# Second pass of a two-pass graph kernel: the order in which VectorE fills the tile buffers

### What is the reference?

```python
# layer 0
e = jnp.concatenate([u, i], axis=0)          # u, i: scaled x @ W + x
h = adj @ (adj.T @ e)
out = layernorm(h) * ln_gamma + ln_beta + res
x = _layernorm(x + out)
# layer 1 (Wt is adj)
h = jnp.tanh(jnp.concatenate([X, tcol], axis=1) @ W1 + b1)
u_intra = h @ W2 + b2
XB = X @ B.T
u_comm = Wt @ XB - jnp.sum(Wt, axis=1, keepdims=True) * XB
x = _layernorm(x + u_intra + u_comm)
```

### What does the change do?

`TURNS` is rewritten: VectorE turns part 0 of piece 0, part 0 of piece 1, part 1 of piece 0, part 1 of piece 1, and so on. Before, it turned parts 0 to 2 of piece 0, then parts 0 to 2 of piece 1, then part 3 of both. The loads, the slots, the buffers, the matmuls and the turns themselves stay as they are; the two waits that count turns look their number up in the same list.

```diff
 TBUF = 3
 
-TURNS = [(h, 0) for h in range(TBUF)] + [(h, 1) for h in range(TBUF)] + [(h, c) for h in range(TBUF, TPG) for c in range(PIECES)]
+TURNS = [(h, c) for h in range(TPG) for c in range(PIECES)]
 FIRST = 4
```

### What does the profiler show before the change?

The page is one execution under the profiler, slowest core; times in us unless marked ns, Lnnn a source line. Parts: engine busy times, 40 slices in busy tenths (PEclk is TensorE's granted clock), DMA queues, the critical chain, the costliest instruction groups (busy, mean ns, idle before and its releaser), DMA issues.

```text
span 911.2 us, 16561 instructions
## 1 busy us (share of the span) xinstructions
PE 811.1 (89%) x6502; PEld 566.2 (62%) x6502; DVE 435.0 (48%) x497; ACT 195.0 (21%) x378; POOL 417.4 (46%) x646
## 2 busy tenths in 40 slices
PE   1889999999999999999999999996878787877875
PEld 1666677777677777777677667773545454545543
DVE  0233233333323333324233376257877777778782
ACT  1223223223232222223223234310010000101010
POOL 7545444443444452634444054223464645455432
PEclk9999999999999999999999999858888887979797
DMA  8999999999999999999999132168999999999970
GB/s 212 298 299 269 294 315 298 299 297 299 310 286 307 304 303 298 307 299 304 290 312 301 32 116 102 69 228 308 359 359 365 340 386 347 373 348 371 352 249 6
DMA packets 132087, 255.44 MB, mean 280 GB/s; under 512 B 50028, under 2 KB 50132, under 8 KB 132052
## 3 DMA queue, kind: packets, MB, share of 16 engines
q0 software_dynamic: 64768, 136.75, 47.8%
q1 hardware_dynamic: 65840, 112.91, 38.0%
q10 hardware_dynamic: 1444, 5.30, 1.6%
HBM read 253.21 MB, written 1.31 MB: 279 GB/s over the span
## 4 chain that ended last, share of the span: by engine, by line
PE 84%; DVE 7%; DMA 5%; ACT 1%; issue 1%; ACTq 1%; POOL 0%; SPq 0%; POOLq 0%; DVEq 0%
PE ps L967 23%; PE ps L806 20%; PE ps L835 19%; PE ps L791 12%; DVE tt L748 6%; DMA raw<-in_adj_dram 3%; PE ps L817 2%; DMA X<-in_x_dram 2%; PE ps L945 1%; PE ps L773 1%; PE ps L899 1%; PE ps L904 1%; PE ps L912 1%; PE ps L881 1%; ACTq L251 1%
## 5 line engine op out<-in xcount | busy, mean ns | idle before, releaser
L263 POOL DMA_DIRECT2D rawq<-in_adj_dram x320 | 225.9, 714 | 227.7 <-DVE VT L612 221.1
L967 PE MATMUL ps<-tt,Zm 128*64 128x256 f32 x1600 | 224.3, 446 | 62.5 <-DVE tt L748 61.6
L748 DVE STREAM_TRANSPOSE tt<-raw 128x1280 f32<-128x1280 f32 x160 | 230.9, 1487 | 77.9 <-PE ps L967 66.4
L967 PEld LDWEIGHTS ps<-tt,Zm 128*64 128x64 f32 x1600 | 141.4, 162 | 137.8 <-issue 89.8
L806 PE MATMUL ps<-raw,E 128*64 128x256 f32 x1600 | 191.9, 385 | 0.0
L401 ACT COPY AT<-ps 128x1024 f32<-128x1024 f32 x120 | 115.6, 1015 | 287.2 <-PE ps L835 286.8
L806 PEld LDWEIGHTS ps<-raw,E 128*64 128x64 f32 x1600 | 114.7, 139 | 58.4 <-issue 3.3
L619 DVE TENSOR_TENSOR hT<-hT,ps 128x512 f32<-128x512 f32 x60 | 41.2, 687 | 182.0 <-PE ps L835 182.0
L791 PE MATMUL ps<-ident,raw 128*128 128x128 f32 x960 | 117.9, 276 | 0.0
L791 PEld LDWEIGHTS ps<-ident,raw 128*128 128x128 f32 x960 | 103.7, 141 | 21.2 <-issue 20.8
L835 PE MATMUL ps<-AT,y 128*64 128x256 f32 x960 | 116.8, 385 | 0.0
(11 more groups left out here) (85 smaller groups left out, 384.1 us busy)
## 6 DMA issues: line engine op xcount, KB each, us to landing
raw<-in_adj_dram SPq DMA_DIRECT2D x100, 1024.0 KB, 7.4
raw<-in_adj_dram POOLq DMA_DIRECT2D x144, 640.0 KB, 10.8
rawq<-in_adj_dram POOLq DMA_DIRECT2D x320, 128.0 KB, 5.6
raw<-in_adj_dram SPq DMA_DIRECT2D x8, 640.0 KB
raw<-in_adj_dram ACTq DMA_DIRECT2D x8, 640.0 KB
out_dram<-X SPq DMA_DIRECT2D x20, 64.0 KB, 4.4
X<-in_x_dram SPq DMA_DIRECT2D x1, 512.0 KB, 9.7
X<-in_x_dram SPq DMA_DIRECT2D x1, 384.0 KB, 17.4
```

The costliest lines, as they stand in the source:

```text
L263: eng.dma_start(rawq[q * BLK:(q + 1) * BLK, slot, :, :], src).then_inc(rawq_in[slot], 16)
L748: dve.transpose(tt[:, v % TBUF, :, rows].rearrange("p j (b r) -> p j b r", r=BLK), blocks).then_inc(tt_made, 1)
L967: ins = pe.matmul(acc(m)[half:half + D, :], Zm[:, k, :], tt[:, v % TBUF, i, :], start=(k < 2), stop=(k >= SETS - 2))
```

### How fast was the old version?

| what | value |
|---|---|
| median of 3 runs | 913.98 us (912.64 to 917.59) |
| the profiled execution's own time, its span | 912.9 us, 911.2 us |
| busy in the span: TensorE matmul, VectorE, GpSimd, ScalarE | 811.1, 435.0, 417.4, 195.0 us |
| second pass, matmuls of line 967 (1600) | 224.3 us busy, 62.5 us idle before them |
| second pass, turns of line 748 (160) | 230.9 us busy, 77.9 us idle before them |
| waits of line 967 for VectorE's turns | 61.6 us |
| waits of line 748 for TensorE, for transfers | 66.4 us, 11.1 us |
| DMA over the span | 255.44 MB, mean 280 GB/s |

### Faster or slower?

The edit saved 3.1% of the run time.

The kernel took 885.31 us (median of 4 runs, 884.24 to 886.64) against 913.31 us before (median of 4, 911.81 to 917.59): the ratio is 0.9686, 95% interval 0.9656 to 0.9716. The profiled execution took 886.64 us, its span is 884.9 us.

What follows compares the result with a forecast made beforehand. Transfers were to bind the new order: 17 x (14.75 - 13.3) = 25 us saved, about 1 us lost early, a few gained at the end, some lost while the queue fills, net 28 us: 886 us, range 877 to 903.

Steps and rivals of the forecast that it cites:

- The circle: Second pass, old order: VectorE and TensorE wait for each other, TensorE 3.13 us in most groups; a group averages 14.75 us.
- The new limit: Second pass, new order: transfers bind, 5.24 MB a group at 395 to 405 GB/s, 13.0 to 13.3 us.
- the queue would no longer run dry: Second-pass DMA: with three further pieces under way the queue should stay filled, unlike at 172 GB/s between 768 and 770 us.
- 17 groups at 25 us: Second pass: 17 groups falling from 14.75 to 13.3 us each save 25 us.
- about 1 us lost at the start: First two groups: the second piece is wanted at turn two, not four, costing about 1 us.
- a few gained at the end: End of the kernel: the last pieces land sooner, gaining a few us more.
- the slow matmuls: Old order's second pass: TensorE restarts at 1.2 GHz; groups take 14.4 us or, with more slow matmuls, 15.7.
- The rival: Second pass: shorter, more frequent pauses hold TensorE at 1.2 GHz, groups some 17.8 us, time 965 us; slower: 0.04.
- 8.5 us for two buffers: TensorE in the second pass: 20 matmul pairs take about 8.5 us at 1.2 GHz.
- restarts at the 1.2 GHz level: Old order's second pass: after standing 3.13 us in most groups, TensorE restarts at 1.2 GHz, 0.50 granted.

### Why was the prediction right?

The main cause of the gain: before, a circle of waits between VectorE and TensorE, with the slow clock that came with it, held a group of the second pass at 14.8 us, more than the 13.3 us that its loads need. A turn is VectorE's transpose of one part of a piece; TensorE needs the turns of both pieces for a part. With three buffers and three turns of the first piece ahead, the third turn waited for TensorE's last read of the group before, and TensorE waited for the turn behind it, 3.1 us in most groups; around its restart the clock fell to the 1.2 GHz level for part of the group. The new order opens this circle, and the loads, at 398 GB/s and 13.3 us a group, set the pace: 885.3 us against 913.3.

**The circle, and not the loads, bound the old order.** This was read from the trace, and the runs show it. With half of the loads left out, the old order took 910.8 us against 913.3; the new order with the same loads left out took 843.9 us. With two of the eight turns swapped, so that TensorE's first buffer no longer stood behind the wait for its last read, the old order took 887.0 us.

**The new limit was named and sized rightly.** The prediction took a group as 5.24 MB at 395 to 405 GB/s, 13.0 to 13.3 us (405 GB/s gives 12.9), and said that the queue would no longer run dry. Between 660 and 850 us the DMA moved 398 GB/s (362 before), and nine groups on end took 13.34 us each; over the last 18 groups the mean is 13.4. Slots came free at the seventh and eighth turn, and three further pieces could be under way, in the old order too, so these do not explain the difference: the queue ran dry before because a group took longer than its loads. The median time from issue to landing of the loads by GpSimd's queue grew from 10.8 to 12.8 us, a sign of a queue that waits for the engines and not the engines for it; before and then after:

```profile
raw<-in_adj_dram POOLq DMA_DIRECT2D x144, 640.0 KB, 10.8
raw<-in_adj_dram POOLq DMA_DIRECT2D x144, 640.0 KB, 12.8
```

The Trainium skill, page "DMA: Bandwidth & Descriptors", section "Where 436 GB/s comes from", says that about 358 GB/s of HBM per core bind such loads; an estimate from that page's figure is 14.6 us a group and a change worth next to nothing, and the measured 398 decides against it. The Trainium skill, page "HBM Reference", section "Specifications (TRN2)", gives about 425 GB/s for a core that streams alone, and this case lies nearer to that.

**The sum.** The medians differ by 28.0 us, the spans of the two profiled executions by 26.3; only the 26.3 can be followed in traces. The prediction put 17 groups at 25 us, about 1 us lost at the start, a few gained at the end, and 28 us net. In the traces the last 18 groups, from the end of the second one's turns (629.9 us before, about 631.6 after) to the last turn's end (896.1 and 872.4), took 266.2 and 240.8 us, so 25.4 less. The first two groups ended 1.7 us later: the second group's second piece landed 0.9 us later in this execution (621.8 against 620.9), and seven turns of the group stood behind it in place of five. From the last turn to the end were 15.1 us before and 12.5 after: TensorE had two buffers left to read behind the last turn (4.54 us), having run slow just before, and now has one (2.38 us). That is 2.6 us. 25.4 - 1.7 + 2.6 = 26.3. The prediction put the gain at the end down to loads that land sooner; these are in the 25.4, and what the end itself gave was TensorE's shorter tail. That the forecast of 28 us met the medians so closely is in part luck: its terms for the start and the end were rough, with no rows for the end, and the traces give 26.3.

**What the prediction left unseparated.** It counted the slow matmuls into the old group but not what they alone were worth. With 12 matmuls on constant data put into TensorE's pause in each group, the granted clock stood at 1.00 from 660 to 850 us and the unchanged order took 886.4 us, as fast as the change within the spread of the runs. With half the loads left out as well, the circle took 12.7 us a group. So of the old 14.75 us, 12.7 are waits and work at full clock, already below the 13.3 us of the loads, and the other 2 us are the slower clock. The pause alone would have cost next to nothing here; the pause with the clock that came with it cost 1.4 us a group. The low stretch also tells the two lengths of a group in the old order apart. It lasted about twice as long in groups of 15.7 us (first row) as in those of 14.4 us (second row; 0.50 is the granted clock):

```profile
754.60:761.40 6.80, 5.93 (x28) 3.75 (x30) 4.86 (x4) 0.00 (x0) 2.36 (x4) 0.50 1.01 376
771.80:775.10 3.30, 3.30 (x18) 2.32 (x16) 1.98 (x2) 0.00 (x0) 0.83 (x2) 0.50 1.01 348
```

**The rival did not come about, though its condition partly did.** The prediction's way to a slower kernel was that shorter pauses would keep TensorE at 1.2 GHz, with groups of 17.8 us; its 8.5 us for two buffers at that level were extrapolated, since in no group of the trace before were two buffers read wholly at 0.50. The waits of TensorE for turns remained, 54.2 us in all (61.6 before), and in 8 of the 14 groups that began between 660 and 850 us the clock still fell near its restart, two buffers in 5.9 to 6.2 us instead of 5.1. But it came back to the full level within the group each time, at a mean of 0.93 granted from 660 to 850 us (0.84 before), and VectorE waited for it for 1.5 us in the whole pass: a group has some 3.5 us over at full clock, and a slow start takes about 1 of it.

### What carries over to other kernels?

When producer and consumer both show waits on each other, look for the one instruction of an in-order engine that stands ahead of what the other needs and itself waits for the other's last work; here letting it change places with the one behind it took the kernel from 913 to 887 us without another buffer. Price the circle against the next limit, here the transfers in windows where their queue is full, because the gain ends there. Where TensorE pauses once in each period, count also the slower matmuls around the pause: half the loads away and a filled pause are two cheap ways to tell circle, clock and transfers apart.

### What did the runs show of the hardware?

The clock did not follow the length of a pause alone. In the trace of the changed kernel TensorE ran at full clock behind a pause of 2.95 us, and behind one of 2.10 us the clock fell to the lower level, while with twelve filling matmuls in the old order the pauses that were left, most of them 0.5 to 1.2 us, left the granted clock at 1.00 from 660 to 850 us. Nor did it always fall in the pause: behind the pause of 2.10 us TensorE had run for 1.1 us at 1.00 when it fell, and in the old order the matmuls restart at 771.14 us and the clock is at 0.50 only from about 771.7 us. The prediction's "restarts at the 1.2 GHz level" is exact only for the groups in which it fell before the restart, as at 754.6 us with the restart at 755.47. The Trainium skill, page "TensorE: Matmul & The Clock Gate", section "HAM oscillation — how this bites in real kernels", tells of a loop whose clock falls in each wait for data. The old order's trace agrees in that the clock fell once in each group with its pause of 3.12 or 3.13 us; it differs in that the fall came in some groups only behind the wait.

Turns in an unbroken row took 1.394 us each, against 1.51 us for one that stood alone: 138 of them took 192.36 us.
